# Wider moving operands for the projection, the logits and the experts' output matmuls

## What was changed

The projection multiplies by a weight tile of 128 columns (96 of weights, 32 of zeros), the logits by one of 128 columns (64 of weights, 64 of zeros), the logits in PSUM areas of two banks each, with two areas in place of three for the transposes. The experts' output matmul has as its moving operand 192 columns: the last 64 of W1, the 64 of W2 and the 64 of b2. Only the products with W2 are read. Two memsets fill the zeros.

```diff
--- before.py
+++ after.py
@@ -49,6 +49,7 @@
 WRING = 7
 YRING = 4
 WROW = HID + 2 * C + 1
+OUT = 3 * C
 
 
 def dve_upto(k):
@@ -103,8 +104,8 @@
         wconv = sb("wconv", [P, 3, C])
         wcol = sb("wcol", [P, 3])
         wst = sb("wst", [NPROJ, C + 1])
-        wcat = sb("wcat", [C + 1, NPROJ])
-        wr = sb("wr", [C + 1, E])
+        wcat = sb("wcat", [C + 1, P])
+        wr = sb("wr", [C + 1, P])
         vecs = sb("vecs", [P, 6, C])
         a_log = sb("a_log", [P, N])
         a_exp = sb("a_exp", [P, 4, N])
@@ -291,8 +292,8 @@
                              pad_rows[:, :].unsqueeze(1).broadcast_to([P, TILES // (2 * UNIT), 2 * UNIT * C])
                              ).then_inc(s_padw, 16)
 
-            sp.dma_start(wr[0:C, :], Wr).then_inc(s_moew, 16)
-            sp.dma_start(wr[C:C + 1, :], br.rearrange("(a e) -> a e", a=1)).then_inc(s_moew, 16)
+            sp.dma_start(wr[0:C, 0:E], Wr).then_inc(s_moew, 16)
+            sp.dma_start(wr[C:C + 1, 0:E], br.rearrange("(a e) -> a e", a=1)).then_inc(s_moew, 16)
 
             for s in range(2):
                 sp.dma_start(packed[:, s * C:(s + 1) * C, 0:HID], W1).then_inc(s_pack, 16)
@@ -486,6 +487,7 @@
             pe.wait_ge(s_wproj, 16 * 6)
             pe.transpose(ps[0:C + 1, 0, 0:NPROJ], wst[:, :], ident[0:NPROJ, 0:NPROJ]).then_inc(s_wT, 1)
             pe.wait_ge(s_wcat, 1)
+            pe.wait_ge(s_zero, 6)
             pe.wait_ge(s_y, NG)
 
             for c in range(CHUNKS):
@@ -510,7 +512,7 @@
                         pe.wait_ge(s_projc, g - GPC + 1)
                     t = banks((2 * k + 6) % 8, 2)
                     for j in range(GL):
-                        last = pe.matmul(t[:, j * P:j * P + NPROJ], uT[:, k, j * P:(j + 1) * P], wcat[:, :],
+                        last = pe.matmul(t[:, j * P:(j + 1) * P], uT[:, k, j * P:(j + 1) * P], wcat[:, :],
                                          start=True, stop=True)
                     last.then_inc(s_proj, 1)
             pe.wait_ge(s_projc, NG)
@@ -545,16 +547,17 @@
                 pe.wait_ge(s_uTc, NG + g + 1)
                 if g >= 2:
                     pe.wait_ge(s_lgc, g - 1)
+                t = banks(4 + 2 * (g % 2), 2)
                 for j in range(GL):
-                    last = pe.matmul(ps[:, 6 + g % 2, j * E:(j + 1) * E], uT[:, g % GPC, j * P:(j + 1) * P], wr[:, :],
+                    last = pe.matmul(t[:, j * P:(j + 1) * P], uT[:, g % GPC, j * P:(j + 1) * P], wr[:, :],
                                      start=True, stop=True)
                 last.then_inc(s_lg, 1)
 
             for g in range(NG):
                 pe.wait_ge(s_ln2, g + 1)
-                if g >= GPC:
-                    pe.wait_ge(s_uTc, NG + g - GPC + 1)
-                t = banks(2 * (g % GPC), 2)
+                if g >= 2:
+                    pe.wait_ge(s_uTc, NG + g - 1)
+                t = banks(2 * (g % 2), 2)
                 for j in range(GL):
                     last = pe.transpose(t[0:C + 1, j * P:(j + 1) * P], xp1[:, g * GL + j, 0:C + 1], ident[:, :])
                 last.then_inc(s_uT, 1)
@@ -599,8 +602,8 @@
                 if n >= 2:
                     pe.wait_ge(s_yb, n - 1)
                 for t in range(2):
-                    last = pe.matmul(ps[:, 6 + n % 2, t * C:(t + 1) * C], hT_e[:, n % 2, t, :],
-                                     w_in[:, n % WRING, t, HID:HID + C], start=True, stop=True)
+                    last = pe.matmul(ps[:, 6 + n % 2, t * OUT:(t + 1) * OUT], hT_e[:, n % 2, t, :],
+                                     w_in[:, n % WRING, t, HID + P - OUT:HID + P], start=True, stop=True)
                 last.then_inc(s_yps, 1)
 
             rows_T(0)
@@ -633,7 +636,7 @@
                     act.activation(xt[:, bass.ds((GL * g + 1) * P, GL * P)], banks(2 * k, 2)[:, 0:GL * P],
                                    ACT.Copy).then_inc(s_xTc, 1)
             act.wait_ge(s_wT, 1)
-            act.activation(wcat[:, :], ps[0:C + 1, 0, 0:NPROJ], ACT.Copy).then_inc(s_wcat, 1)
+            act.activation(wcat[:, 0:NPROJ], ps[0:C + 1, 0, 0:NPROJ], ACT.Copy).then_inc(s_wcat, 1)
             act.wait_ge(s_gnvar, 1)
             act.activation(gn[:, 2:3], gn[:, 1:2], ACT.Sqrt, bias=eps[:, 0:1]).then_inc(s_gnsd, 1)
 
@@ -730,14 +733,15 @@
                 act.wait_ge(s_uT, NG + g + 1)
                 if g >= GPC:
                     act.wait_ge(s_lg, g - GPC + 1)
-                act.activation(uT[:, g % GPC, :], banks(2 * (g % GPC), 2)[0:C + 1, 0:GL * P], ACT.Copy
+                act.activation(uT[:, g % GPC, :], banks(2 * (g % 2), 2)[0:C + 1, 0:GL * P], ACT.Copy
                                ).then_inc(s_uTc, 1)
 
             def logits_copy(g):
 
                 act.wait_ge(s_lg, g + 1)
                 act.activation(logits[:, GL * g:GL * (g + 1), :],
-                               ps[:, 6 + g % 2, 0:GL * E].rearrange("p (l n) -> p l n", n=E), ACT.Copy
+                               banks(4 + 2 * (g % 2), 2)[:, 0:GL * P].rearrange("p (l n) -> p l n", n=P)[:, :, 0:E],
+                               ACT.Copy
                                ).then_inc(s_lgc, 1)
 
             std(0)
@@ -798,6 +802,8 @@
             dve.memset(xt[:, 0:P], 0.0).then_inc(s_zero, 1)
             dve.memset(xt[:, (L + 1) * P:(L + 2) * P], 0.0).then_inc(s_zero, 1)
             dve.memset(x_w1[:, P + T_IN * C:(L + 2) * P], 0.0).then_inc(s_zero, 1)
+            dve.memset(wcat[:, NPROJ:P], 0.0).then_inc(s_zero, 1)
+            dve.memset(wr[:, E:P], 0.0).then_inc(s_zero, 1)
 
             for s, n in ((s_h, H_CR), (s_hcv, HCV_CR), (s_hcp, HCP_CR), (s_g, G_CR), (s_h2, H2_CR),
                          (s_add, ADD_CR)):
@@ -1096,7 +1102,7 @@
                 if n >= YRING:
                     dve.wait_ge(s_st[k], 16 * (n // YRING))
                 dve.wait_ge(s_yps, n + 1)
-                dve.tensor_tensor(y_e[:, k], ps[:, 6 + n % 2, 0:2 * C].rearrange("p (t d) -> p t d", d=C),
+                dve.tensor_tensor(y_e[:, k], ps[:, 6 + n % 2, 0:2 * OUT].rearrange("p (t d) -> p t d", d=OUT)[:, :, OUT - P:OUT - C],
                                   w_in[:, n % WRING, :, HID + C:HID + 2 * C], ALU.add).then_inc(s_yb, 1)
 
             relu_B(0)
```

## What the kernel has to compute

```python
h = tok(x)                                    # depthwise conv, stride 2; normalise; PReLU
u = layernorm(h)
dt, B, C = softplus(u @ W_dt.T + b_dt), u @ W_B.T + b_B, u @ W_C.T + b_C     # 64 + 16 + 16 columns
h = h + ssm(u, dt, B, C)                      # a scan over the 63 steps, 16 states a channel
xf = layernorm(h).reshape(-1, 64)             # 8064 rows
logits = xf @ Wr + br                         # 64 columns
topk_logits, topk_idx = top_k(logits, 2); gates = softmax(topk_logits)
for e in range(64):
    y = relu(xf @ W1[e] + b1[e]) @ W2[e] + b2[e]      # 64 -> 128 -> 64
    out = out + combine[:, e:e + 1] * y
```

## The kernel as it stood

| | us |
|---|---|
| median of 3 runs | 1131.69 (1129.15 to 1133.59) |
| profiled execution | 1130.45, span 1128.4 |
| TensorE matmuls, busy | 568.1 |
| VectorE / GpSimd / ScalarE, busy | 613.8 / 563.0 / 318.1 |
| output matmuls (L602), busy | 140.0, 504 instructions |
| hidden matmuls (L591), busy | 100.7, 504 instructions |
| logits (L549) / projection (L513), busy | 27.7 / 22.4, 126 instructions each |

### Profiler output for the unedited kernel

One profiled execution on the slowest core, in us unless ns is written; L12 is line 12 of the kernel. 1 busy time (PEld: TensorE's weight loads), 2 busy tenths in 40 slices (PEclk: granted clock), 3 DMA queues, 4 the chain that ended last, 5 costly groups with the idle time before them and its releaser, 6 DMA issues.

```text
span 1128.4 us, 9107 instructions
## 1 busy us (share of the span) xinstructions
PE 568.1 (50%) x2036; PEld 368.2 (33%) x2036; DVE 613.8 (54%) x996; ACT 318.1 (28%) x525; POOL 563.0 (50%) x399
## 2 busy tenths in 40 slices
PE   5648215566666666558000211399991119996000
PEld 5547001122121122158000110277771017774000
DVE  1596599999999999859996000133320003335111
ACT  2223825444444444375000000133320003331000
POOL 0012159979979979600487777200017740002775
PEclk9856658776777667855555555555555555555555
DMA  8999900000000000000020211378772218873111
GB/s 291 237 110 69 40 0 1 0 1 0 0 0 0 0 0 0 0 0 1 14 85 26 59 54 49 81 199 201 197 197 65 48 33 208 200 199 86 49 50 42
DMA packets 154222, 81.56 MB, mean 72 GB/s; under 512 B 102018, under 2 KB 148994, under 8 KB 154178
## 3 DMA queue, kind: packets, MB, share of 16 engines
q1 hardware_dynamic: 110514, 64.32, 29.5%
q10 hardware_dynamic: 35600, 8.47, 3.4%
q0 software_dynamic: 8064, 8.27, 2.8%
HBM read 58.31 MB, written 31.13 MB: 79 GB/s over the span
## 4 chain that ended last, share of the span: by engine, by line
PE 27%; POOL 27%; issue 15%; DVE 15%; another core or an unknown queue 8%; ACT 3%; DMA 1%; ACTq 1%; SPq 1%; POOLq 0%; DVEq 0%
PE ps L602 11%; POOL hh_ring L408 10%; PE ps L591 7%; POOL w_ring L383 6%; POOL sorted_rows L431 6%; POOL xt L439 5%; DVE hh_ring L953 2%; PE ps L581 2%; PE ps L463 2%; PE ps L530 2%; DVE mi L1020 1%; PE ps L513 1%; ACTq L771 1%; DVE w_ring L1008 1%
## 5 line engine op out<-in xcount | busy, mean ns | idle before, releaser
L530 PE MATMUL ps<-hh_ring,ident 128*128 128x512 f32 x272 | 191.5, 846 | 163.5 <-POOL hh_ring L408 138.1
L439 POOL DMA_INDIRECT xt<-expert_out,slot_i x126 | 123.6, 981 | 279.0 <-DMA expert_out<-x_w 241.2
L431 POOL DMA_INDIRECT sorted_rows<-xp,slot_i x126 | 130.3, 1034 | 113.6 <-DVE slot_i L1062 76.4
L602 PE MATMUL ps<-x_w 128*128 128x64 f32 x504 | 140.0, 434 | 62.0 <-issue 44.3
L383 POOL TENSOR_TENSOR w_ring<-xt,bc 128x1024 f32<-128x1024 f32 x64 | 153.8, 2409 | 22.7 <-DVE xt L916 22.7
L408 POOL TENSOR_TENSOR hh_ring<-hh_ring,bc 128x1024 f32<-128x1024 f32 x60 | 141.8, 2363 | 39.5 <-DVE hh_ring L953 31.6
L530 PEld LDWEIGHTS ps<-hh_ring,ident 128*128 128x128 f32 x272 | 61.9, 249 | 292.3 <-POOL hh_ring L408 202.5
L1089 DVE TENSOR_SCALAR x_w<-ps,x_w 128x128 f32<-128x128 f32 x126 | 44.3, 352 | 189.4 <-PE ps L591 102.9
L602 PEld LDWEIGHTS ps<-x_w 128*128 128x128 f32 x504 | 116.8, 322 | 90.4 <-issue 72.0
L953 DVE TENSOR_TENSOR_SCAN hh_ring<-ps,w_ring 128x1024 f32<-128x1024 f32 x64 | 145.8, 2279 | 0.1
L591 PE MATMUL ps<-x_w 64*128 64x128 f32 x504 | 100.7, 498 | 79.0 <-issue 79.0
(11 more groups left out here) (153 smaller groups left out, 607.3 us busy)
## 6 DMA issues: line engine op xcount, KB each, us to landing
x_w<-packed SPq DMA_DIRECT2D x252, 128.5 KB
sorted_rows<-pad_rows SPq DMA_DIRECT2D x2, 4032.0 KB, 19.0
x_w<-sorted_rows SPq DMA_DIRECT2D x42, 192.0 KB
expert_out<-x_w ACTq DMA_DIRECT2D x126, 64.0 KB
packed<-in_L_ffn_W SPq DMA_DIRECT2D x3, 2048.0 KB, 43.8
x_w<-in_x SPq DMA_DIRECT2D x7, 448.0 KB, 8.1
packed<-in_L_ffn_b SPq DMA_DIRECT2D x1, 2048.0 KB, 70.0
sorted_rows<-xp,slot_i POOLq DMA_INDIRECT x126
```

The lines of the kernel that those rows point to most:

```text
L431: pool.indirect_dma_start(out=sorted_rows[k], out_offset=bass.IndirectOffsetOnAxis(ap=slot_i[:, k, l:l + 1], axis=0), in_=xp1[:, l, 0:C], ...
L439: pool.indirect_dma_start(out=y[:, l, :], out_offset=None, in_=expert_out[k], in_offset=bass.IndirectOffsetOnAxis(ap=slot_i[:, k, l:l + 1] ...
L530: last = pe.matmul(ps[:, i, :], ident[:, :], hh_ring[:, buf, i * BANK:(i + 1) * BANK], start=(k < 0), stop=(k == N - 1), skip_group_check= ...
L602: last = pe.matmul(ps[:, 6 + n % 2, t * C:(t + 1) * C], hT_e[:, n % 2, t, :], w_in[:, n % WRING, t, HID:HID + C], start=True, stop=True)
```

## Measured

New time over old: 0.9801, so faster.

The changed kernel takes 1108.45 us (median of 9 runs, 1101.5 to 1115.15) against 1131.71 us (median of 10 runs) before: ratio 0.9801, 95% interval 0.9773 to 0.9829. It is 23.3 us faster, about half of the 48 us forecast. The profiled execution took 1111.3 us, with a span of 1109.4 us.

The account below looks back on a forecast made before the run. TensorE was taken to set the pace at clock 0.50, DMA once the clock rose. Savings of 25 and about 20 us in the experts' stretches plus 3 us elsewhere sum to 48 us, giving 1084 us, range 1060 to 1118.

Parts of the forecast that it names:

- the clock would rise in the experts' stage: Experts' stage: outputs of 192 columns leave hardly a moment without moving columns, so the clock rises from 0.50.
- at most 1.4: Experts' stage, clock risen: a pair costs TensorE at most 4 x 0.21 + 4 x 0.11 + 0.11 = 1.4 us.
- the clock would stay up and DMA bandwidth would be the next bound, at 1.65 us a pair: Experts' stage: clock stays up throughout; DMA, at 1.6 us a pair, becomes the bound, taken as 1.65 us.
- The forecast of 45 us for the two stretches: Experts' stage: 62 pairs save 0.4 us each, 25 us, in the first stretch; 53 pairs about 20 us in the second.
- What a pair costs at the low clock: Experts' four output passes at 0.50: some 0.3 us more; the slow case, 115 pairs paying 0.35 us each, about 1172 us.
- the projection and the logits would bring 3 us: Projection and logits: their passes also quicken and add 3 us of saving, with VectorE following closely behind.
- short passes hold the clock down: Experts' stage: short passes waiting for weight loads seem to hold the clock down; 96-column projection matmuls saw 0.54 to 1.00.

## Looking back

### Why the prediction was right in direction and twice too large

**That the clock would rise in the experts' stage: right, and it is the main cause of the gain.** With the experts' outputs alone at 192 columns the kernel took 1109.99 us against 1129.26, ratio 0.9826, and the full change has 0.9801. The granted clock in the first stretch went from 0.50 to 0.84, which takes the untouched hidden matmuls of a pair from 0.80 to 0.49 us and a pair of tiles from 1.99 to 1.38, where the forecast had said at most 1.4. GpSimd waits for the experts' outputs once at the end of each of the stage's two stretches; these two waits fell by 22.8 us, from 241.2 to 218.4, and that is the gain of 23.3 us.

**That the clock would stay up and DMA bandwidth would be the next bound, at 1.65 us a pair: the step that failed.** The forecast of 45 us for the two stretches took it that data arrive whenever the DMA engines have room, and that nothing would bring the clock down again. What came next was one load issued late: the sorted rows come in loads of three pairs, each issued one load ahead, behind the weight loads in the same queue. At 1.99 us a pair that was early enough; at 1.38 us TensorE stood before the transposes for 19.6 us in the two stretches. After one such wait of 1.84 us the clock was down again, with pairs at 2.52 us; three of the twenty new waits ended so, and one of 2.21 us didn't. With that load issued three pairs earlier the kernel took 1084.18 us, ratio 0.9611, and GpSimd's waits fell by another 23.2 us; the 46.0 us in all (241.2 - 195.2) are near the 45 forecast for the stage. That the two sums agree so well is partly luck: a pair took less than the forecast 1.65 us, and the low-clock start of each stretch, which the forecast left out, worked the other way. The same edit on the kernel before gave 1.0010, so the lateness is a consequence of the faster clock. With the early load bandwidth was the bound, at a DMA share of 1.00, 255 GB/s and 1.50 us a pair. The forecast had this right in kind: where its clock was up the changed kernel already had a share of 0.96 and 1.61 us a pair (760 to 800 us). What it had not counted were the waits for rows and the low-clock pairs.

The Trainium skill, in "TensorE: Matmul & The Clock Gate", section "HAM oscillation — how this bites in real kernels", describes such a loop: a wait for DMA lets the clock fall, and the next group of matmuls starts slow. The trace agrees in kind and not in each case: one pair after the wait of 1.84 us still ran fast and the next one slow, and after the wait of 2.21 us the clock stayed up.

**What a pair costs at the low clock: mis-sized.** The forecast put 0.3 us, at most 0.35, on the four output passes. They took 1.65 us in place of 1.11, and the pair 2.52 in place of 1.99 us, 0.53 more. The forecast also had no pairs at the low clock at all, where the two stretches begin with some 9 and 11.5 us of them.

**That the projection and the logits would bring 3 us: wrong.** Wide operands in these two alone gave a ratio of 1.0003 (0.9990 to 1.0017). The logits are busy for 30 of 30 us at a clock of 0.50 both before and after, with 146 and 143 instructions. The forecast had read the rise in the projection, from 0.54 to 1.00, as an effect of 96-column matmuls. But the same matmuls ran at 0.50 from 80 to 90 us, and with 128 columns the rise comes in the last third of the stage too, and no earlier.

**That short passes hold the clock down: half right.** Outputs of 128 columns raised it off and on (0.50 to 0.84 in neighbouring windows, ratio 0.9937 over six of ten executions, 0.998 by the medians of all), outputs of 192 columns for most of the time. Each fall with 128 columns came behind a wait for rows, and they were not run with the rows loaded earlier. But 64-column outputs with a 256-column matmul behind them, the same sum of columns, left it at 0.50 and cost 110 us, ratio 1.098. What holds the clock down in that form stays open.

### What to carry to other kernels

A stage at half the TensorE clock without a gap can gain from more work of the right form, but the form has to be measured: added columns gave -2% in the output matmuls, nothing in the projection and the logits, and +10% as a matmul of their own. Where an engine is about to get faster, don't only compare it with the bandwidth of the next resource; look for each load how far ahead it is issued, and count that lead in the new, shorter time. Here three tile pairs more of lead, worth nothing before, doubled the gain (1108.45 to 1084.18 us).

### What the runs showed of the hardware that was not expected

- TensorE was busy without a gap from 500 to 530 us in the logits (128-column transposes and matmuls over 65 rows) and its clock stayed at 0.50, while in the experts, with outputs of 192 columns, it rose from 0.50 after 9 and 11.5 us without a gap. The Trainium skill, in "TensorE: Matmul & The Clock Gate", section "What's actually happening", has the clock set by how busy the engine has been of late; busy as this profile counts it is not enough here.
- Idle times as short as 1.60 to 1.84 us, in a stream that was otherwise dense, were followed by a fall of the clock within 2 us, three times with outputs of 192 columns; one of 2.21 us was not. With outputs of 128 columns each of eight, of 1.46 to 2.98 us, was followed by a fall.
- In the low state a group of four passes with weight loads took 1.11 us at 64 columns, 1.22 at 128 and 1.65 at 192: the second 64 columns cost 0.11 us, the third 0.43. In the high state the same groups took 0.71 us at 128 and 0.92 at 192.
